# Five regroupings and one-column selections in a two-layer graph kernel

### What does this kernel compute?

```python
# layer 0, graph part: 100000 edges (src, dst), 8 relations
msg = Hr[src, etypes] * norm
agg = segment_sum(msg, dst)                       # relation pass

# layer 1, graph part: five times over the same edges
agg = segment_sum(x[src], dst) / max(deg, 1)      # the layers
x_new = relu((ALPHA * x0 + (1 - ALPHA) * agg) @ W)
x = x + x_new_of_the_fifth + linear_attention

# layer 1, feed-forward part: 131072 edges of their own, dst below 8192
h = (layernorm(x) @ W_gat).reshape(M, 4, 4)
e = leaky_relu(a_src[src] + a_dst[dst])
e_max = segment_max(e, dst)                       # maximum pass
ee = exp(e - e_max[dst])
denom = segment_sum(ee, dst)                      # sum pass
agg = segment_sum(h[src] * ee / denom[dst], dst)  # sum pass
out = top-2 gated mixture of 4 experts, scored from agg
```

### Which lines change?

The second binning compares, scans and copies by predicate in groups of seven instead of compare, scan, multiply and add for each tile. Fillers point at rows spread over the table instead of row 0. The maximum pass stores all 26 columns of the gathered rows, and the sum pass reads them back in that form. The last normalisation is fused with the projection, its statistics are taken in the fifth layer, and the staging copies fall away. In the sum pass VectorE makes the selections of a step in one bf16 instruction, two steps ahead, and GpSimd adds the sums into the node table. In the relation pass and the layers each slot's selection is an instruction of its own, with a scalar operand per partition.

```diff
@@ -506,14 +514,19 @@
                 dve.drain()
             v.drain().then_inc(S("bin_dve"), 1)
             bin_offsets(dve, 2)
-            with dve.Fori(0, NT, 1) as h:
-                v.tensor_scalar(mask, hi, iota_r[:, col(h)], None, ALU.is_equal)
-                dve.drain()
-                v.tensor_tensor_scan(scan, on, mask, off[:, col(h)], ALU.mult, ALU.add)
-                dve.drain()
-                v.tensor_tensor(scan, scan, mask, ALU.mult)
-                dve.drain()
-                v.tensor_tensor(rank, rank, scan, ALU.add)
+            with dve.Fori(0, NT // SEVEN, 1) as c:
+                v.tensor_scalar(members2[0], hi, iota_r[:, col(c * SEVEN)], None, ALU.is_equal)
+                dve.drain()
+                for i in range(SEVEN):
+                    if i:
+                        v.copy_predicated(rank, members2[(i - 1) % 3], scans2[(i - 1) % 2])
+                    v.tensor_tensor_scan(scans2[i % 2], on, members2[i % 3], off[:, col(c * SEVEN + i)],
+                                         ALU.mult, ALU.add)
+                    if i + 1 < SEVEN:
+                        v.tensor_scalar(members2[(i + 1) % 3], hi, iota_r[:, col(c * SEVEN + i + 1)], None,
+                                        ALU.is_equal)
+                    dve.drain()
+                v.copy_predicated(rank, members2[(SEVEN - 1) % 3], scans2[(SEVEN - 1) % 2])
                 dve.drain()
             bin_place(dve, 2, 0, J2)
...
@@ -637,9 +650,11 @@
         def group_sel(dve, ph, tab, word, it, g, to=sel):
-            lo = tab[:, bass.ds(it * RING + g * GRP, GRP), word:word + 1].bitcast(F32)
-            nc.vector.tensor_tensor(to[:, g * GRP:g * GRP + GRP, :], bc(iota_r[:, :].unsqueeze(1), [P, GRP, P]),
-                                    bc(lo, [P, GRP, P]), ALU.is_equal).then_inc(S(ph + "_sel"), 1)
+            for c in range(GRP):
+                s = g * GRP + c
+                lo = tab[:, bass.ds(it * RING + s, 1), word].bitcast(F32)
+                ins = nc.vector.tensor_scalar(to[:, s, :], iota_r[:, :], lo, None, ALU.is_equal)
+            ins.then_inc(S(ph + "_sel"), 1)
         def sums(s):
...
@@ -746,8 +761,8 @@
             def keep(it, rnd, b, unit, prev):
                 for half in range(2):
                     sp.wait_ge(S(f"ga_got{b}{half}"), rnd * (8 * 16) + 8 * 16)
-                sp.dma_start(ag[bass.ds(it * P, P), :].rearrange("p (s c) -> p s c", c=C20),
-                             a_gr[:, b, :, 0:C20]).then_inc(S(f"ga_st{b}"), 16)
+                sp.dma_start(ag[bass.ds(it * P, P), :].rearrange("p (s c) -> p s c", c=C26),
+                             a_gr[:, b, :, :]).then_inc(S(f"ga_st{b}"), 16)
                 if prev:
                     for e, t, j, half, par in y_tiles(prev):
                         sp.wait_ge(S("eo_act"), t + (e * NT + 1 + 2))
...
@@ -800,10 +815,13 @@
             g.memset(k_nm[1][:, JF:J1], 0.0)
             pool.drain().then_inc(S("edges_cleared"), 1)
-            for f, W in ((fill1, W1R), (fill2, W2R)):
+            for f, W, n, row in ((fill1, W1R, FILL, R), (fill2, W2R, FILL2, 1)):
                 fv = f.rearrange("p (t w) -> p t w", w=W)
+                step = row * ((N - n) // P)
+                assert (P - 1) * step + (n - 1) * row < N * row
                 g.memset(f, 0)
                 pool.drain()
+                g.iota(fv[:, :, 0], [[row, n]], base=0, channel_multiplier=step)
                 g.memset(fv[:, :, 1].bitcast(F32), -1.0)
             pool.drain().then_inc(S("fills"), 1)
             ii = cut(ringf, 2 * J2 + 2 * STEPS, [P], I32)
...
@@ -878,19 +896,18 @@
                             bass.IndirectOffsetOnAxis(ap=idx[:, b * RING + s, :], axis=0)).then_inc(
                                 S(f"ga_got{b}{s // 8}"), 16)
-            pool.wait_ge(S("ga_dmm"), NIT2 * RING + RING)
-            pool.wait_ge(S("ga_nsel"), NIT2 * NG)
             with pool.Fori(0, NIT2 // 2, 1) as q:
                 for b in range(2):
                     n = q * 2 + b
-                    pool.wait_ge(S("gb_mm"), n + 1)
-                    pool.nop(nofuse=True)
-                    g.tensor_copy(a_lo[b], tab2[:, bass.ds(n * RING, RING), 1].bitcast(F32))
-                    pool.drain()
-                    for s in range(RING):
-                        ins = g.tensor_scalar(a_sel[b][:, s, :], iota_r[:, :], a_lo[b][:, s:s + 1], None, ALU.is_equal)
-                        if s % GRP == GRP - 1:
-                            ins.then_inc(S("gb_sel"), 1)
+                    hits = nc.values_load_multi_w_load_instructions(
+                        hit2[0:1, bass.ds(n * (RING // 2), RING // 2)], engines=(mybir.EngineType.Pool,),
+                        min_val=0, max_val=NT - 1)[1]
+                    pool.wait_ge(S("gb_part"), n + 1)
+                    for pair in range(RING // 2):
+                        o = node(a_sum, hits[pair])
+                        g.tensor_tensor(o, o, a_parts[b][:, pair, :], ALU.add)
+                        dr = pool.drain()
+                    dr.then_inc(S("gb_sum"), 1)
         def stage_pass(act, ph, evac=None, mms=1, start=None):
...
@@ -1374,16 +1392,25 @@
                     gc_fin(layer, k - 1)
                 gc_fin(layer, NGR - 1)
-            ln_tensor(pe, 3)
             pe.wait_ge(S("w_gat"), 16 * 6)
-            pe.wait_ge(S("ln_xt"), 4 * NT)
-
-            def gt(t, te, slot, first, last):
-                pe.wait_ge(S("st"), t + (6 * NT + 1))
-                if not first:
+
+            def gt(t):
+                pe.wait_ge(S("ln_xt"), 3 * NT + t + 1)
+                if t > 1:
                     pe.wait_ge(S("gt_dve"), t - 1)
-                mm2(pb[slot][:, 0:16], slot, lambda h: a_wg[:, h, :], 16).then_inc(S("gt_mm"), 1)
-            tiles(pe, gt)
+                for h in range(2):
+                    m = te_.matmul(pb[2 + t % 2][:, 0:16], xt[:, t, h, :], a_wg[:, h, :], start=(h == 0), stop=(h == 1))
+                m.then_inc(S("gt_mm"), 1)
+            for t in range(NT):
+                pe.wait_ge(S("ln_normed"), 3 * NT + t + 1)
+                if t > 1:
+                    pe.wait_ge(S("ln_xt"), 3 * NT + t - 1)
+                for h in range(2):
+                    m = te_.transpose(pb[t % 2][:, h * P:h * P + P], xn[:, t % 2, h * P:h * P + P], ident[:, :])
+                m.then_inc(S("ln_turned"), 1)
+                if t:
+                    gt(t - 1)
+            gt(NT - 1)
             pe.wait_ge(S("rows"), 1)
...
@@ -1488,23 +1515,22 @@
                                    start=(s % 2 == 0), stop=(s % 2 == 1))
                 m.then_inc(S("gb_mm"), 1)
-            def step(n, b):
-                hits = pe_hits(n + 1)
-                turn(n + 1, 1 - b, range(NG // 2))
-                weighted(n, b)
-                turn(n + 1, 1 - b, range(NG // 2, NG))
-                node_values(n + 1, hits)
             pe.wait_ge(S("ga_red"), NIT2 * RING + 4)
             pe.sem_inc(S("gb_mm"), 2)
             pe.wait_ge(S("self_z"), 1)
-            turn(0, 0)
-            node_values(0, pe_hits(0))
+            for b in range(2):
+                turn(b, b)
+                node_values(b, b, pe_hits(b))
             with pe.Fori(0, NIT2 // 2 - 1, 1) as q:
-                step(q * 2, 0)
-                step(q * 2 + 1, 1)
-            step(NIT2 - 2, 0)
+                for b in range(2):
+                    n = q * 2 + b
+                    hits = pe_hits(n + 2)
+                    weighted(n, b)
+                    turn(n + 2, b)
+                    pe.wait_ge(S("gb_z"), n + 1)
+                    node_values(n + 2, b, hits)
+            weighted(NIT2 - 2, 0)
             weighted(NIT2 - 1, 1)
-
         @block.vector
...
@@ -1841,16 +1871,21 @@
                 gc_renew(layer, NGR - 1)
                 dve.drain()
-            ln_vector(dve, 3)
-
-
+            ln_moments(dve, 3)
+
+            def gt_row(t):
+                dve.wait_ge(S("gt_mm"), t + 1)
+                v.tensor_copy(a_rows[:, t, 0:16], pb[2 + t % 2][:, 0:16]).then_inc(S("gt_dve"), 1)
             dve.wait_ge(S("w_gat"), 16 * 6)
-
-            def gt(t, te, slot, first, last):
-                dve.wait_ge(S("gt_mm"), t + 1)
-                o = a_rows[:, t, 0:16] if isinstance(t, int) else a_rows[:, col(t), 0:16].rearrange("p a n -> p (a n)")
-                v.tensor_copy(o, pb[slot][:, 0:16]).then_inc(S("gt_dve"), 1)
-            tiles(dve, gt)
+            for t in range(NT):
+                if t > 1:
+                    dve.wait_ge(S("ln_turned"), 3 * NT + t - 1)
+                v.tensor_scalar(xn[:, t % 2, :], xs[:, t, :], one(mean, t), one(rstd, t),
+                                ALU.subtract, ALU.mult).then_inc(S("ln_normed"), 1)
+                if t > 1:
+                    gt_row(t - 2)
+            gt_row(NT - 2)
+            gt_row(NT - 1)
             dve.drain()
             sh3, sh4 = [P, NT, 16], [P, NT, HEADS]
             tmp = a_sum[:, :, 0:16]
...
@@ -1909,13 +1944,24 @@
```

(137 more changed lines are left out.)

### What does the profiler show before the change?

One profiled execution on the slowest core, in us unless ns is written; L12 is line 12 of the kernel. 1 busy time (PEld: TensorE's weight loads), 2 busy tenths in 40 slices (PEclk: granted clock), 3 DMA queues, 4 the chain that ended last, 5 costly groups with the idle time before them and its releaser, 6 DMA issues.

```text
span 11942.8 us, 154685 instructions
## 1 busy us (share of the span) xinstructions
PE 7037.2 (59%) x32485; PEld 5234.4 (44%) x32486; DVE 5680.4 (48%) x12576; ACT 2166.2 (18%) x6442; POOL 8477.5 (71%) x9148
## 2 busy tenths in 40 slices
PE   0830555686876656556655665665656899864331
PEld 0310333453435555555555555555555455432221
DVE  8453444333154444444444444444445555534556
ACT  0310333211251001000100010000001455432111
POOL 5777777777777776777677767776775677645884
PEclk9965787677897688777777776678677899976555
DMA  1310333300102334333433343343333344586002
GB/s 40 121 57 1 98 103 103 68 8 1 27 1 74 102 103 111 103 102 103 111 102 103 102 110 102 103 110 103 102 102 84 33 38 38 31 24 59 13 14 74
DMA packets 619338, 861.86 MB, mean 72 GB/s; under 512 B 321772, under 2 KB 450904, under 8 KB 612696
## 3 DMA queue, kind: packets, MB, share of 16 engines
q0 software_dynamic: 333248, 671.98, 26.6%
q1 hardware_dynamic: 285976, 188.63, 5.9%
HBM read 727.66 MB, written 132.38 MB: 72 GB/s over the span
## 4 chain that ended last, share of the span: by engine, by line
POOL 38%; issue 26%; PE 16%; DMA 7%; DVE 7%; DVEq 3%; ACT 1%; SPq 1%; POOLq 0%; ACTq 0%
POOL ring L625 24%; POOL bins L563 7%; POOL ring L876 7%; PE pb L1143 4%; PE pb L1353 3%; PE pb L1177 2%; DMA ye<-xn 2%; PE pb L1273 2%; PE pb L1264 1%; DVEq L1549 1%; DVE ring L1943 1%; PE pb L1364 1%; DMA ring<-rows,idx 1%; DMA ring<-featA,idx 1%; SPq L771 1%
## 5 line engine op out<-in xcount | busy, mean ns | idle before, releaser
L1353 PE MATMUL pb<-sel,ring 128*128 128x128 f32 x16640 | 3079.8, 361 | 2141.6 <-issue 1665.0
L1353 PEld LDWEIGHTS pb<-sel,ring 128*128 128x128 f32 x16640 | 2857.9, 267 | 2371.4 <-issue 1852.7
L625 POOL DMA_INDIRECT ring<-featA,idx x2496 | 2434.0, 975 | 858.7 <-issue 750.3
L1816 DVE TENSOR_TENSOR big<-big,pb 128x256 f32 x4160 | 1752.1, 421 | 2707.3 <-PE pb L1353 1849.7
L625 POOL DMA_INDIRECT ring<-featB,idx x1664 | 1620.3, 974 | 585.5 <-issue 496.9
L876 POOL DMA_INDIRECT ring<-rows,idx x1120 | 1058.1, 945 | 673.8 <-ACT idx L1041 337.4
L563 POOL DMA_INDIRECT bins<-pay x1024 | 1004.1, 981 | 372.4 <-issue 372.4
L993 ACT COPY idx<-tab 128x4 int32 (+1 forms) x1040 | 201.9, 195 | 4956.0 <-PE pb L1353 4955.9
L563 POOL DMA_INDIRECT bins<-big x782 | 832.2, 1064 | 367.3 <-issue 290.4
L1884 DVE TENSOR_REDUCE ring<-pb 128x4 f32<-128x512 f32 x1120 | 704.8, 683 | 711.4 <-PE pb L1405 678.6
L641 DVE TENSOR_TENSOR sel<-iota_r,tab 128x512 f32<-128x512 f32 x1252 | 871.1, 696 | 312.2 <-issue 304.7
(11 more groups left out here) (384 smaller groups left out, 7459.2 us busy)
## 6 DMA issues: line engine op xcount, KB each, us to landing
hr<-big SPq DMA_DIRECT2D x49, 1024.0 KB, 3.9
ring<-featA,idx POOLq DMA_INDIRECT x2496
ring<-featB,idx POOLq DMA_INDIRECT x1664
ye<-xn SPq DMA_DIRECT2D x196, 128.0 KB
big<-ye SPq DMA_DIRECT2D x196, 128.0 KB, 3.0
ring<-rows,idx POOLq DMA_INDIRECT x1120
bins<-pay POOLq DMA_INDIRECT x1024
ring<-hr,idx POOLq DMA_INDIRECT x832, 2.8
```

The lines of the kernel that those rows point to most:

```text
L625: nc.gpsimd.indirect_dma_start(dst_of(s), None, table, bass.IndirectOffsetOnAxis(ap=idx[:, s, :], axis=0)).then_inc(S(f"{ph}_got{g}"), 16)
L1353: m = te_.matmul(sums(s)[:, h * P:h * P + P], ring[:, s, h * P:h * P + P], sel[:, s, :], start=True, stop=True)
L1816: v.tensor_tensor(o, o, sums(s), ALU.add)
```

### How long did it take before?

| | us |
|---|---|
| median of 3 runs | 11908.6 |
| profiled execution, time | 11944.75 |
| profiled execution, span | 11942.8 |
| PE busy | 7037.2 (59%) |
| VectorE (DVE) busy | 5680.4 (48%) |
| ScalarE (ACT) busy | 2166.2 (18%) |
| GpSimd (POOL) busy | 8477.5 (71%) |
| relation pass, about | 1215 to 2300 |
| the five layers, about | 3650 to 9180 |
| maximum pass, about | 9300 to 10950 |
| sum pass, about | 10950 to 11720 |

### What did the forecast say?

Ahead of the attention passes GpSimd was taken to set the pace, at 1.25 us per 128 rows gathered. 11,909 less 555 us of savings plus 60 us of added cost gave 11,414, stated as 11,410 us, range 11,210 to 11,660.

### Did it help?

New time over old: 0.9486, so faster.

The kernel takes 11295.5 us (median of 4 runs, 11292.04 to 11298.94), the kernel before 11908.89 us: a ratio of 0.9486, 95% interval 0.9469 to 0.9502. The profiled spans are 11942.8 and 11295.6 us, 647 us apart; the medians are 613 us apart, as the profiled execution of the kernel before (11944.75 us) took 36 us more than its median.

| stage | before us | after us | change |
|---|---|---|---|
| ahead of the layers, the relation pass among it | 3675 | 3655 | -20 |
| five layers | 5498 | 5293 | -205 |
| last normalisation and projection | 125 | 92 | -33 |
| attention maximum pass | 1638 | 1406 | -232 |
| attention sum pass | 916 | 758 | -158 |

A forecast was written before the change was run, and what follows sets the result against it.

The forecast's parts named there:

- fillers and store, maximum pass: End of the attention maximum pass: spread filler rows and whole-row stores should give 20 us a step again, minus 250 us.
- fillers, ends of the layers: End of each layer: row-0 fillers slow the stores the next layer waits for; estimated minus 80 us over the layers.
- selections moved to VectorE, sum pass: Attention sum pass: one VectorE selection replaces GpSimd's sixteen, a step falls from 11.0 to about 8.5 us, minus 175 us.
- normalisation fused with the projection: Last normalisation and projection: fusing them shortens a 120 us stretch by about 50 us.
- one instruction per selection: Relation pass and layers: four short selections may lengthen 4992 gathers by 0.02 us each, plus 100 us, 60 counted.
- The selection term: Relation pass and layers: short selections holding a port that descriptor writing needs, counted as plus 60 us.
- The slack that the forecast gave VectorE: Relation pass and layers: some 1.5 us per group, into which selections of 1.1 us plus issue gaps should fit.

### Why was the prediction right, and where it was wrong?

The forecast was 11,410 us in a range of 11,210 to 11,660, faster with a chance of 0.94. Measured were 11,295.5 us: inside the range, 115 us below the forecast. The ratio to the kernel before is 0.9486. Term by term, as the profiled executions show it (their stages fall by 648 us in all, the medians by 613):

| term | forecast us | found us |
|---|---|---|
| fillers and store, maximum pass | -250 | -232 |
| fillers, ends of the layers (the layers' 205 less the gathers' 104) | -80 | -101 |
| selections moved to VectorE, sum pass | -175 | -158 |
| normalisation fused with the projection | -50 | -33 |
| one instruction per selection | +60 | -127 |

**The largest cause is that filler slots no longer fetch one row**, together with the store of whole rows 333 of the 648 us. It was forecast from the slow end of the maximum pass, where steps that hold only filler took 33 us and not 20 while bytes moved fell. With all fillers put back at row 0 and nothing else, the kernel took 11,560.14 us in a single run: 147 us more in the maximum pass and 108 us more over the five layers. There GpSimd waits for stores before it starts the next layer, 157 us in the kernel before, 56 us in the kernel after and 161 us with the fillers put back. In the slow end the gathers' packets took 78% of the DMA engines' time for 2.59 MB, with spread rows 11% for 3.22 MB. The store of 20 of 26 columns, which the forecast counted as a partner, is none by itself: with the narrow store put back alone the maximum pass took 1407 us against 1406. Beside fillers at row 0 it is one: there the pass took 1638 us with the narrow store and 1553 us with whole rows.

**The selection term had the wrong sign, and that is the step that failed.** The forecast knew of the possibility that short VectorE operations hold a port that GpSimd's descriptor writing needs, priced it at 0.02 us a gather and counted 60 us of loss. It did not ask what the old instruction did to the gathers. It had the number in hand: a mean of 0.975 us and 0.30 us of issue do not make the 1.25 us from gather to gather that it named; a gather of 0.95 us does. In the kernel before, from 3720 to 4620 us, gathers that started during the 0.69 us comparison of four slots took 1.209 us on average, the others 0.947 us. Such waits were 127 us of GpSimd's time in the relation pass and the layers, where GpSimd sets the pace. With the four-slot comparison put back alone the gathers took 113 us more and the kernel 11,403.65 us, a ratio of 0.9559 (0.9544 to 0.9575) to the kernel before instead of 0.9486. By the ratios this cause is worth 87 us of the kernel's time. The slack that the forecast gave VectorE, 1.5 us for each group of four slots, was too small: by its own 2550 us busy of 5530 us, over the layers' 1040 groups, it is 2.9 us, and the new selections fit.

The loss needs two things at once, and each was taken away alone. With the comparison still 0.69 us long in the layers but its ramp (the node numbers 0 to 127 that it compares with) read from PSUM, no gather of 1396 took over 1.0 us, and the ratio was 0.9474 (0.9458 to 0.949). With two SBUF inputs but one short instruction for each slot, the ratio was the same 0.9474. So the scalar operand as such gained nothing measurable here; what gained is that no long instruction with two SBUF inputs is left. A rule fits this: the Trainium skill, "SBUF — State Buffer", section "Who interferes with whom", says that a VectorE instruction with two SBUF inputs contends with a GpSimd instruction that reads SBUF, because its second input comes through a read interface that both share. The traces agree: 1.181 us with both inputs in SBUF, 0.949 us with one in PSUM, for gathers inside a selection. That it is the gather's read of its indices that waits is inferred, from the constant 0.81 to 0.83 us that a long gather needs after the selection's end. The same section of the Trainium skill says that tensor_scalar can run in a mode that takes the shared pair whole, and so can hold up GpSimd. Of that little is seen here: gathers inside the new selections took 0.962 us, 0.014 us more than elsewhere, and 0.969 us where the same short selections had two SBUF inputs instead.

**The sum pass was right in mechanism, and near in size by luck.** GpSimd's selections took most of each step before, 9.9 us of it, and left the path. The forecast read 11.0 us a step before and gave 8.5 us after. The pass ran to 11,851 us and not to 11,720, so a step was 12.36 us, from the first to the last sum; after it is 10.04 us. The forecast was 1.4 us short on the one and 1.5 us on the other, so their difference came out near, 2.5 us forecast and 2.3 us found. Before, what was missed is that GpSimd waits for TensorE's sums ahead of its next selections, 175 us over the pass. After, it lies in waits of VectorE. In the kernel after, one step of its timeline reads:

```profile
10798.74 2.29 DVE L1956 TENSOR_TENSOR sel<-ring 128x2048 bf16<-128x2048 bf16 x1 [1.20 <-PE pb L1514]
10799.09 2.02 POOL L908 TENSOR_TENSOR ring<-ring,tab 128x20 f32 x1 [0.23 <-issue]
...
10804.28 0.42 DVE L1973 TENSOR_TENSOR ring<-ring 128x256 f32<-128x256 f32 x1 [1.88 <-ACT ring L1145]
...
10807.42 0.98 PE L1514 MATMUL pb<-tab,sel 128*128 128x60 bf16 x16 [2.84 <-DVEq L1979]
```

VectorE waits 1.20 us for TensorE's sums ahead of the selection and 1.88 us for ScalarE's exponential, which stands behind ScalarE's copies of the turned selections. The forecast had added VectorE's waits without a price of their own.

**The fusion** was forecast at 50 us and brought 33: the stretch is 92 us and was 125, and 14 us of the 92 is one store that has to land before the first gather.

### What carries over to other kernels?

Where GpSimd issues the gathers and sets the pace, look at the spread of the gather's length and not at its mean alone, and ask of each VectorE instruction that runs beside it how many of its inputs come from SBUF and how long it lasts: cut it short, or put one input in PSUM. Padding slots of a gather should point at rows that are spread out, since many reads of one row slowed here not only the gather's own transfers but also the stores beside them. A new cost has to be set against what the replaced instruction already cost its neighbours.

### What did the runs show that was not expected?

- A 0.69 us tensor_tensor with both inputs in SBUF held a gather's end to 0.81 to 0.83 us after its own end, but not when the gather started in the instruction's first 0.02 us. Four such instructions for one slot each, 0.29 us long and 0.90 us from first to last, left the mean gather at 0.949 us. About 0.970 us had been expected.
- The same interference runs in the sum pass: GpSimd's add of 20 values takes 0.22 us alone and 2.02 us when VectorE's 2.29 us selection starts just ahead of it. No cost is seen there, as GpSimd waits 361 us of the pass for VectorE's sums.
- With fillers at row 0, the steps whose 2048 gathered rows of 104 bytes are one and the same row kept the DMA share at 0.91 and moved 31 GB/s, against 0.21 and 42 GB/s with spread rows. The gathers' instructions on GpSimd were no longer for it: 944 ns either way.
